# Score tiles ahead of the last projection, and the projection in two column parts

### What is the reference?

```python
h = layernorm(x)
scores = (h @ Q.T) @ (h @ K.T).T / sqrt(1024)
x = x + softmax(scores) @ (h @ VO)
h = layernorm(x)
# ternary weights, activations rounded to 8 bits per row
x = x + (round(h / a_scale * 127) @ w_quant.T) * (w_scale * a_scale / 127)
```

### What does the change do?

Early score tiles of key group 6 that stood behind the last projection move to tile 31's step, ahead of it; those of group 7 stay behind it. The last projection is split into 384 columns, which wait for three tiles of the group, and 128 columns, which wait for the fourth; one eviction follows both. Two score tiles of block 1 are placed ahead of the matmuls of the shift's rows, and the tiles in the loop over block 0 move up by two, so its last two steps have none. VectorE's order of maxima is the same as before.

```diff
--- before.py
+++ after.py
@@ -41,9 +41,11 @@
 
 
 
+
+S1_AHEAD = 2
 S1_STEPS = [[] for _ in range(NT + 1)]
 for s, (t, j) in enumerate(S1_EARLY):
-    S1_STEPS[min(4 * j + 7 + t, NT)].append(s)
+    S1_STEPS[NT if j == NG - 1 else min(4 * j + 7 + t, NT - 1)].append(s)
 
 
 def kq_evicted(g):
@@ -671,6 +673,17 @@
                                     start=(c == 0), stop=(c == DC - 1))
                 last.then_inc(t_kq, 1)
 
+            def project_last():
+
+                g = NG - 1
+                e.wait_ge(a_kq, kq_evicted(g - 2))
+                for c0, c1 in ((0, 384), (384, 512)):
+                    e.wait_ge(a_xT, 4 * g + c1 // 128)
+                    for c in range(DC):
+                        last = e.matmul(pb[g % 2][:, c0:c1], KQT[:, 128 * c:128 * c + 128],
+                                        xnT[g % 2][:, 512 * c + c0:512 * c + c1], start=(c == 0), stop=(c == DC - 1))
+                last.then_inc(t_kq, 1)
+
             def s1(s):
                 t, j = S1_ALL[s]
                 e.wait_ge(a_kq, kq_evicted(max(t // 4, j)))
@@ -809,9 +822,11 @@
                     project(i // 4 - 1)
                 for s in S1_STEPS[i]:
                     s1(s)
-            project(NG - 1)
+            project_last()
             for s in S1_STEPS[NT]:
                 s1(s)
+            for s in range(S1_AHEAD):
+                s1(S1_END[0] + s)
             rows(0)
             st(0, 0)
             st(0, 1)
@@ -820,7 +835,8 @@
                 pv(0, 1, kb)
                 if kb + 2 < NT:
                     st(0, kb + 2)
-                s1(S1_END[0] + kb)
+                if kb + S1_AHEAD < NT:
+                    s1(S1_END[0] + S1_AHEAD + kb)
             for n in range(NB):
                 for slot in range(8 if n == 0 else 0, 32):
                     k = 32 * n + slot
```

### Where does the old version spend its time?

The page is one execution under the profiler, slowest core; times in us unless marked ns, Lnnn a source line. Parts: engine busy times, 40 slices in busy tenths (PEclk is TensorE's granted clock), DMA queues, the critical chain, the costliest instruction groups (busy, mean ns, idle before and its releaser), DMA issues.

```text
span 503.4 us, 8318 instructions; the slowest of 8 cores (497.5 to 503.4 us)
## 1 busy us (share of the span) xinstructions
PE 449.9 (89%) x2482; PEld 236.3 (47%) x2482; DVE 269.4 (54%) x500; ACT 189.5 (38%) x328; POOL 229.9 (46%) x170
## 2 busy tenths in 40 slices
PE   0368686699999999999999999999999999999966
PEld 0244343144444444444444444444466766667722
DVE  2769793467788771542606253342616344854182
ACT  0688897166735562423222132232220111111030
POOL 5898794178869888544343334454330000000000
PEclk9998788789999999999999999999999999999989
DMA  8988686920000000103031121303030622111012
GB/s 200 322 262 262 228 252 164 218 39 1 0 2 1 1 1 1 21 2 105 1 104 40 65 64 42 106 1 105 1 105 26 224 87 83 43 43 44 1 42 83
DMA packets 20186, 42.74 MB, mean 85 GB/s; under 512 B 9648, under 2 KB 9648, under 8 KB 20144
## 3 DMA queue, kind: packets, MB, share of 16 engines
q1 hardware_dynamic: 18960, 39.85, 24.8%
q0 software_dynamic: 1184, 2.36, 3.2%
HBM read 34.08 MB, written 8.39 MB: 84 GB/s over the span
## 4 chain that ended last, share of the span: by engine, by line
PE 86%; ACT 5%; issue 5%; DMA 2%; DVE 2%; POOLq 0%; SPq 0%; ACTq 0%; DVEq 0%
PE pb L706 33%; PE pb L717 11%; PE pb L751 10%; PE pb L799 10%; PE pb L698 6%; PE pb L679 5%; PE pb L670 4%; PE pb L661 3%; ACT PT L538 2%; DMA PT<-xb 2%; PE pb L792 1%; PE pb L777 1%; PE pb L763 1%; PE pb L730 1%; ACT xqT L545 0%
## 5 line engine op out<-in xcount | busy, mean ns | idle before, releaser
L706 PE MATMUL pb<-PT,xn 128*128 128x512 bf16 x768 | 195.8, 381 | 0.8 <-ACT PT L570 0.4
L272 POOL TENSOR_TENSOR ssum<-ssum,PT 128x512 f32<-128x512 f32 x120 | 138.6, 1155 | 98.1 <-ACT PT L570 89.2
L570 ACT ACTIVATE PT<-pb 128x512 bf16<-128x512 f32 x128 | 74.3, 598 | 143.0 <-PE pb L698 143.0
L706 PEld LDWEIGHTS pb<-PT,xn 128*128 128x128 bf16 x768 | 75.0, 98 | 93.3 <-issue 10.0
L320 DVE TENSOR_REDUCE pmax<-pb 128x1 f32<-128x512 f32 x128 | 85.5, 689 | 30.2 <-PE pb L679 29.8
L390 DVE SCALAR_TENSOR_TENSOR hx<-pb,rinv,hx 128x512 f32<-128x512 f32 x24 | 16.9, 746 | 99.4 <-PE pb L751 78.7
L717 PE MATMUL pb<-PT,xn 128*128 128x256 bf16 x512 | 59.0, 273 | 0.0
L661 PE MATMUL pb<-ident,xn 128*128 128x128 bf16 x256 | 24.6, 256 | 36.0 <-ACT xn L530 18.8
L751 PE MATMUL pb<-VOc,OT 128*128 128x512 bf16 x240 | 54.3, 379 | 0.0
L717 PEld LDWEIGHTS pb<-PT,xn 128*128 128x128 bf16 x512 | 49.9, 98 | 8.2
L257 POOL TENSOR_SCALAR xn<-PT,mv,rstd 128x1024 bf16<-128x1024 f32 x13 | 49.1, 3781 | 9.7 <-ACT rstd L526 9.7
(11 more groups left out here) (88 smaller groups left out, 356.1 us busy)
## 6 DMA issues: line engine op xcount, KB each, us to landing
PT<-xb SPq DMA_DIRECT2D x30, 512.0 KB, 6.7
hx<-xb SPq DMA_DIRECT2D x18, 512.0 KB, 4.2
y<-hx SPq DMA_DIRECT2D x12, 512.0 KB, 3.0
PT<-wt SPq DMA_DIRECT2D x8, 512.0 KB, 5.6
VOc<-vo POOLq DMA_DIRECT2D x1, 2048.0 KB, 24.0
y<-PT SPq DMA_DIRECT2D x3, 512.0 KB, 2.8
y<-PT SPq DMA_DIRECT2D x2, 256.0 KB, 2.0
KQT<-kq POOLq DMA_DIRECT2D x1, 256.0 KB, 9.7
```

What stands on the lines that cost most here:

```text
L272: e.tensor_tensor(out=acc, in0=first, in1=PT[n % 2][:, 512 * kb:512 * kb + 512], op=OP.add).then_inc(g_sum, 1)
L570: e.activation(out=PT[n % 2][:, 512 * kb:512 * kb + 512], in_=pb[2 + kb % 2][:], func=AF.Exp).then_inc(a_exp, 1)
L706: last = e.matmul(pb[c % 2][:], xn[:, 1024 * kb + 128 * c:1024 * kb + 128 * c + 128], PT[n % 2][:, 512 * kb:512 * kb + 512], start=(kb == ...
```

### How fast was the old version?

| what | value |
|---|---|
| time, median of 3 runs (lowest to highest) | 505.58 us (505.33 to 506.03) |
| profiled execution: its own time, span of the slowest core | 504.89 us, 503.4 us |
| spans of the eight cores | 497.5 to 503.4 us |
| TensorE busy | 449.9 us (89%) |
| VectorE busy | 269.4 us (54%) |
| GpSimd busy | 229.9 us (46%) |
| ScalarE busy | 189.5 us (38%) |
| chain that ended last, share of TensorE | 86% |

### What was predicted before the run?

Ahead of the loop over block 0 a chain of waits was the bound, from the loop on TensorE. Gains of 1.4 us (chain) and 0.43 us (two score tiles) summed to 1.8 us, giving 503.8 us, range 502.4 to 505.2.

### Did it help?

The edit hardly moved the run time (-0.31%).

The changed kernel takes 504.23 us (median) against 505.23 us for the kernel before, each the median of 22 runs. Two runs of each were over 4% longer (in the changed kernel's two, the cores of one die showed a lower clock); they are in the medians but not in the ratio, which is 0.9969 with a 95% interval of 0.9956 to 0.9983. That is 1.6 us of 505 (0.9 to 2.2). The profiled execution took 502.73 us, its longest core 501.2 us; the eight cores lie between 494.8 and 501.2 us.

What follows compares the result with a forecast made beforehand.

Steps and rivals of the forecast that it cites:

- a shorter chain of waits ahead of the loop: Between last token tile and loop over block 0: shortening the ScalarE, TensorE, VectorE waits reaches the end almost whole.
- one of its terms, 0.43 us: Loop over block 0, last two iterations: losing their score tiles, at 0.22 us per matmul, saves another 0.43 us.
- the key eviction 0.7 us sooner: After the last projection: its eviction starts at an estimated 88.0 instead of 88.73, 0.7 us sooner.
- the gain to the last maximum at 1.4 us: VectorE before the loop: four maxima of 0.61 us behind the key eviction end near 91.8 instead of 93.24.
- The split's price: Last projection: no cost entered for splitting; after 86.50 some 0.6 us of the 384-column part and eight narrow matmuls remain.
- the uncertain term: TensorE's granted clock at the loop over block 0: begins at 0.50, is at 0.52 up to 104 us.
- the earlier start only feeds the slow stretch: Loop over block 0: starting 1.4 us earlier puts more work at low clock, leaving 0.7 + 0.43 = 1.1 us gain.
- it brings the rise forward: Loop over block 0: the earlier start makes the clock rise sooner, for more than 2 us of gain.
- The way to no gain: Loop over block 0: low clock lasts 4 us longer against the work, costs 2 us, eats the 1.8, giving 505.7 us.

### Why was the prediction right, and which term was not?

The prediction was 503.8 us with a range of 502.4 to 505.2; measured were 504.23 us, and a ratio of 0.9969 to the kernel before, with an interval of 0.9956 to 0.9983. The gain forecast was 1.8 us, the gain measured 1.6 (0.9 to 2.2). The mechanism, a shorter chain of waits ahead of the loop, was right. That the sum came so near is in part luck: one of its terms, 0.43 us, is not there, the clock gave 0.6 us on the mean core that the sum did not hold, and the slowest core kept less of it all than the mean core.

**The main cause: a chain of waits between the last token tile and the loop over block 0 became 1.5 to 1.6 us shorter.** From the end of ScalarE's copy of tile 31 to VectorE's negation of the row maxima it took 6.84 us on all eight cores before, and 5.21 to 5.33 us after. Two parts of the change do that, and each was run alone. Putting the score tiles of key group 6 ahead of the last projection brought the negation to 6.13 us: their maxima fill time in which VectorE sat idle, and only four maxima are left behind the key eviction. (Three maxima are 1.83 us; only 0.71 are saved, because VectorE then waits 2.14 us for the first of the four.) Splitting the projection into 384 and 128 columns brought it to 5.85 us: most of it runs while tile 31 is still being copied, and the key eviction comes 1.0 us sooner. The savings of 0.71 and 0.99 us nearly add up, because the projection's end and the maxima behind it are links of one chain.

**The estimates of that chain were right.** The prediction put the key eviction 0.7 us sooner; measured were 0.8 to 0.9 us. It put the gain to the last maximum at 1.4 us; measured were 1.5 to 1.6 us. Both were read off the trace before: what the projection waited for, VectorE's idle time, and 0.61 us per maximum. The split's price was rightly left out: sixteen matmuls took 1.91 us where eight took 1.89. The Trainium skill's page "TensorE: Matmul & The Clock Gate" (section "Wait — 56ns, not 53.3ns?") states a fixed cost of about 2.5 ns for each matmul at full clock. By that, eight more cost 0.02 us, an estimate from the page, and the trace agrees.

**The step that failed: the two score tiles set ahead were to save 0.43 us at the loop's end. They save nothing.** The prediction multiplied two tiles by TensorE's pace of 0.22 us. That is the price of a matmul where TensorE is the limit, and in the last two steps of the loop it isn't. With the tiles in the loop, products there start 0.78 and 1.20 us apart; with the tiles gone, 0.79 and 1.20. The next product waits for the last exponential, and the one after it for the eviction of the output. With order and split but without the two tiles, the first output eviction comes 38.52 us after the copy of tile 31 on the mean of the eight cores, exactly as with them.

**What stood in its place: the clock.** The prediction called TensorE's granted clock the uncertain term and left it out of the sum. The first output eviction of block 0 came 2.3 us sooner on the mean of the eight cores (40.80 to 38.52 us), while the first product of the loop came 1.6 us sooner (10.78 to 9.14 us, again the mean). The loop's own length times its granted clock is 27.0 to 27.3 us in both kernels, so the difference of some 0.6 us is clock: the loop starts at 0.50 in both, and on most cores the rise to 1.00 comes earlier against the work. Around the gap the clock was at 0.50 for 10.2 us on seven of the eight cores before, and for only 6.8 us on six of them after. The prediction had two cases: the earlier start only feeds the slow stretch (1.1 us of gain), or it brings the rise forward (more than 2 us). The mean core's 2.3 us are the second case; the metric's 1.6 lies between the two. The way to no gain that it named, the low clock lasting 4 us longer, did not come: on no core was it longer than 10.2 us. How often the rise comes early rests on one profiled execution of each kernel. In the two with both the order and the split it did on 11 of 16 cores; in the four without both (the kernel before, and each of the three parts alone) on 8 of 32.

That the clock falls because TensorE waits was shown by filling those waits. With 17 matmuls added that nobody reads, the clock stayed at 1.00 throughout, the loop took 27.25 us on every core (29.05 to 29.75 in the changed kernel), and the kernel came to 0.9953 of the time before (0.9933 to 0.9974). That interval overlaps the changed kernel's own, so what the filling is worth in the metric is not shown. The Trainium skill's page "TensorE: Matmul & The Clock Gate" (section "HAM oscillation — how this bites in real kernels") describes this: waits between groups of matmuls throttle the clock to half, and the next group starts cold. The trace agrees, 0.50 in and behind the waits, 1.00 with them filled.

**Why the slowest core gained less than the mean core.** The metric moved by 1.6 us, the mean core's stretch by 2.3, and from there to the end the mean core takes 375.2 us before and 375.1 after. More runs show the same: against 25 runs of the kernel before on one chip and 7 on another, the mean of the eight spans is 2.4 and 2.0 us shorter in 20 runs of the changed kernel, the longest span only 1.2 and 1.0. The slowest core is set as much by when the token loop ends: in the profile before, the copy of tile 31 ended between 81.66 and 88.73 us on the eight cores, and after, between 81.75 and 88.35, with a mean of 84.80 in both. The change does not touch that. The core with the latest copy before had a mean granted clock of 0.82 from 20 to 80 us, the one with the earliest 0.94. That this spread accounts for the difference is argued, not shown.

### What carries over to other kernels?

Between two stages, follow the chain to the operation that starts the next stage, and count what each engine still has to do behind the last arrival: work that can go ahead of it, and a part of the last operation that needs only what is already there, both shorten the chain. The split did so in full (the key eviction and the negation both came 1.0 us sooner); the work moved ahead only until the engine met its next wait (1.83 us moved, 0.71 saved). Price a removed instruction by the distance between its neighbours, not by the engine's pace elsewhere: at this loop's end TensorE had a wait in which the two tiles were free. Where TensorE waits in such a gap, add what the clock costs behind it, by length times granted clock of the next stage.

### What was not expected of the hardware?

The gap also costs time behind it. In the changed kernel the loop takes 29.05 to 29.75 us where it takes 27.25 us at full clock, 1.8 to 2.5 us more, about as much as the whole change saves on the mean core. Seventeen matmuls without a purpose, set into waits of 0.4 to 2.4 us, made this stretch shorter by 2.5 us on the mean core and equal to within 0.12 us on all eight, where it had spread over 0.7 us.
